# All 100 embedding tiles gathered by GpSimd, with the copies and the first layer's relus on VectorE

## What was changed

The tiles that came as single rows go to GpSimd. Table 0 becomes the first in the order of parts. VectorE copies each transposed part and each late tile to SBUF just ahead of its addition, copies the picked rows, and does both halves of the first layer's relu. ScalarE issues all 13 loads of the picked table ahead of the body and then does only the sigmoids.

```diff
-    OTHERS = [t for t in range(1, T) if t not in LATE_TABLES and t != PICK_TABLE]
-    PARTS = [(t, q) for t in OTHERS[:-4] for q in range(2)] + [(0, 0)]
-    PARTS += [(t, q) for t in OTHERS[-4:-1] for q in range(2)] + [(0, 1)]
-    PARTS += [(t, q) for t in OTHERS[-1:] for q in range(2)]
+    OTHERS = [t for t in range(T) if t not in LATE_TABLES and t != PICK_TABLE]
+    PARTS = [(t, q) for t in OTHERS for q in range(2)]
...
 @block.sync
-            sp.wait_ge(bytes_ready, 1)
-            for t, c in BY_SYNC:
...
-                        fetch_row(sp, regs[i], t, c, lo + i)
...
 @block.gpsimd
-            gp.wait_ge(next_steps, 4)
-            gather(1, 0, next_row[:, :], gathered[part_of(1, 0)])
+            gp.wait_ge(next_steps, 3)
+            gather(0, 2, next_row[:, :], gathered[part_of(0, 2)])
...
 @block.vector
             for i, (_, q) in enumerate(PARTS):
-                dve.wait_ge(copied, i + 1)
+                dve.wait_ge(turned, i + 1)
+                if i >= SLOTS:
+                    dve.wait_ge(used, i - SLOTS + 1)
+                nc.vector.tensor_copy(emb_t[:, i % SLOTS, :], turn[i % 2][:, 0:HW]).then_inc(copied, 1)
...
+                if i == PICK_PARTS[1] - 1:
+                    dve.wait_ge(hot_used, BLOCKS)
+                    nc.vector.tensor_copy(pick_t[:, :], pick_bank[:, :]).then_inc(pick_copied, 1)
...
-            def relu_h1_high(c):
-                dve.wait_ge(h1_high_done, c + 1)
-                nc.vector.tensor_scalar(h1[:, 1, chunk(c)], first_chunk(1, c), b1_col[:, 1:2], 0.0,
-                                        ALU.add, ALU.max).then_inc(h1_high_ready, 1)
+            def relu_h1(c):
+                for k, (done, ready) in enumerate([(h1_low_done, h1_low_ready), (h1_high_done, h1_high_ready)]):
+                    dve.wait_ge(done, c + 1)
+                    nc.vector.tensor_scalar(h1[:, k, chunk(c)], first_chunk(k, c), b1_col[:, k:k + 1], 0.0,
+                                            ALU.add, ALU.max).then_inc(ready, 1)
...
-            def add_tile(n):
+            def copy_and_add_tile(n):
                 c, g = divmod(n, LATE)
-                dve.wait_ge(late_copied, n + 1)
+                dve.wait_ge(late_turned, n + 1)
+                nc.vector.tensor_copy(late_t[:, n, :], late_turn(n)).then_inc(late_copied, 1)
...
 @block.scalar
-            for i in range(LAST):
-                act.wait_ge(turned, i + 1)
...
-                nc.scalar.copy(emb_t[:, i % SLOTS, :], turn[i % 2][:, 0:HW]).then_inc(copied, 1)
...
-                if i < PIECES:
-                    load_piece(act, i)
...
-                    fetch_row(act, regs.pop(0), t, c, b)
+            for i in range(PIECES):
+                load_piece(act, i)
...
             for c in range(CH):
-                copy_tile(c * LATE)
-                if c >= 1:
-                    relu_h1_low(c - 1)
-                if c >= 2:
-                    squash(c - 2)
-                copy_tile(c * LATE + 1)
-            relu_h1_low(CH - 1)
-            squash(CH - 2)
-            squash(CH - 1)
+                squash(c)
```

More of the change, by code:

```diff
@@ L7 @@
 I32 = mybir.dt.int32
-U8 = mybir.dt.uint8
 ALU = mybir.AluOpType
@@ L15 @@
 SLOTS = 6
[L16 to L19, removed]
 PICK_TABLE = 12
@@ L34, in build @@
     TILES = LATE * CH
-    ROW = D * 4
     PER = V // P
@@ L43, in build @@
     assert LATE == 2 and B == CH * P and D == P and H2 == P and KH == 2 and T * CH <= P and W1_CUTS[-1] == T
-    assert all(t == 0 for t, c in BY_SYNC + BY_SCALAR)
-    OTHERS = [t for t in range(1, T) if t not in LATE_TABLES and t != PICK_TABLE]
-    PARTS = [(t, q) for t in OTHERS[:-4] for q in range(2)] + [(0, 0)]
-    PARTS += [(t, q) for t in OTHERS[-4:-1] for q in range(2)] + [(0, 1)]
-    PARTS += [(t, q) for t in OTHERS[-1:] for q in range(2)]
+    OTHERS = [t for t in range(T) if t not in LATE_TABLES and t != PICK_TABLE]
+    PARTS = [(t, q) for t in OTHERS for q in range(2)]
     LAST = len(PARTS)
-    assert HALF == 2 and LAST == (BODY - 1) * 2 and PARTS[0][1] == 0 and PARTS[1][1] == 1
+    assert HALF == 2 and LAST == (BODY - 1) * 2 and PARTS[:2] == [(0, 0), (0, 1)]
     PICK_PARTS = (2, LAST - 8)
@@ L66, in blocks @@
         return range((i - lo) * BLOCKS // (hi - lo), (i + 1 - lo) * BLOCKS // (hi - lo)) if lo <= i < hi else range(0)
[L68 to L73, removed]
+    BODY_TILES = [tile for i in range(LAST) for tile in tiles(i)]
+    assert BODY_TILES[:2] == [(0, 0), (0, 2)]
     def part_of(t, c):
         return PARTS.index((t, c % 2))
-    def by_pool(i):
-        return sum(not rows_apart(t, c) for t, c in tiles(i))
     rows = tables.rearrange("t v d -> (t v) d")
-    row_bytes = tables.bitcast(U8).rearrange("t v d -> t (v d)")
     ctx = ExitStack()
@@ L124, in build @@
         next_neg = sb("next_neg", [P, 1])
-        next_sum = sb("next_sum", [P, 1])
         next_row = sb("next_row", [P, 1], I32)
@@ L133, in build @@
         cat_row = sb("cat_row", [T * CH, P])
-        cat_byte = sb("cat_byte", [T * CH, P], I32)
         base = sb("base", [P, T, CH], I32)
@@ L197, in build @@
         rows_ready = sem("rows_ready")
-        bytes_ready = sem("bytes_ready")
-        fetched = {tile: sem(f"fetched{tile[0]}_{tile[1]}") for tile in BY_SYNC + BY_SCALAR}
         pick_cat_loaded = sem("pick_cat_loaded")
@@ L247, in load_piece @@
                 eng.dma_start(block_rows[0:REST, PER, :], tables[PICK_TABLE, PER * P:V, :]).then_inc(blocks_loaded[i], 16)
[L249 to L257, removed]
         block = ctx.enter_context(nc.Block())
@@ L264, in _ @@
                 sp.dma_start(first_cat[:, :], cat[0:1, 0:P].rearrange("a p -> p a")).then_inc(first_loaded, 16)
-                sp.dma_start(next_cat[:, :], cat[1:2, 0:P].rearrange("a p -> p a")).then_inc(next_loaded, 16)
+                sp.dma_start(next_cat[:, :], cat[0:1, 2 * P:3 * P].rearrange("a p -> p a")).then_inc(next_loaded, 16)
             for i, loaded in enumerate(w1_loaded):
@@ L269, in _ @@
                              ).then_inc(loaded, 16)
-            sp.wait_ge(bytes_ready, 1)
-            for t, c in BY_SYNC:
-                for lo in range(0, P, REGS):
-                    regs = load_places(sp, t, c, lo)
-                    for i in range(REGS):
-                        fetch_row(sp, regs[i], t, c, lo + i)
-                    del regs
             for c in range(CH):
@@ L335, in turn_part @@
             def turn_part(i):
-                if by_pool(i):
-                    pe.wait_ge(gathered[i], 16 * by_pool(i))
+                pe.wait_ge(gathered[i], 16 * HALF)
                 if i >= 2:
@@ L340, in turn_part @@
                 for j, (t, c) in enumerate(tiles(i)):
-                    if (t, c) in fetched:
-                        pe.wait_ge(fetched[t, c], 16 * P)
                     mm = nc.tensor.transpose(turn[i % 2][:, chunk(j)], emb[:, t, c, :], ident[:, :])
@@ L495, in _ @@
             dve.wait_ge(next_steps, 2)
-            nc.vector.tensor_tensor(next_sum[:, :], next_neg[:, :], next_lim[:, :], ALU.add).then_inc(next_steps, 1)
-            dve.wait_ge(next_steps, 3)
-            nc.vector.tensor_scalar(next_row[:, :], next_sum[:, :], float(V), None, ALU.add).then_inc(next_steps, 1)
+            nc.vector.tensor_tensor(next_row[:, :], next_neg[:, :], next_lim[:, :], ALU.add).then_inc(next_steps, 1)
             dve.wait_ge(base_ready, 1)
@@ L503, in _ @@
                                     ALU.add).then_inc(rows_ready, 1)
-            nc.vector.tensor_scalar(cat_byte[:, :], cat_row[:, :], float(ROW), None, ALU.mult).then_inc(bytes_ready, 1)
             dve.wait_ge(num_turned, 1)
@@ L555, in _ @@
                         hot_block(j)
+                if i == PICK_PARTS[1] - 1:
+                    dve.wait_ge(hot_used, BLOCKS)
+                    nc.vector.tensor_copy(pick_t[:, :], pick_bank[:, :]).then_inc(pick_copied, 1)
                 if i == PICK_END:
-                    dve.wait_ge(pick_copied, 1)
                     dve.wait_ge(added, i + 1)
@@ L583, in _ @@
             for c in range(CH):
-                add_tile(c * LATE)
+                copy_and_add_tile(c * LATE)
                 if c >= 1:
-                    relu_h1_high(c - 1)
-                add_tile(c * LATE + 1)
+                    relu_h1(c - 1)
+                copy_and_add_tile(c * LATE + 1)
                 if 1 <= c < CH - 1:
                     relu_h2(c - 1)
-            relu_h1_high(CH - 1)
+            relu_h1(CH - 1)
             relu_h2(CH - 2)
@@ L611, in _ @@
             nc.scalar.activation(table_warm[:, :], ident[0:1, 0:1], ACT.Sigmoid)
-            act.wait_ge(bytes_ready, 1)
-            places = [(t, c, b) for t, c in BY_SCALAR for b in range(P)]
-            regs = []
-            for i in range(LAST):
-                act.wait_ge(turned, i + 1)
-                if i >= SLOTS:
-                    act.wait_ge(used, i - SLOTS + 1)
-                nc.scalar.copy(emb_t[:, i % SLOTS, :], turn[i % 2][:, 0:HW]).then_inc(copied, 1)
```

(22 more changed lines are left out.)

## The computation

```python
emb = jax.vmap(lambda tab, idx: tab[idx])(tables, cat_features)
emb_btd = jnp.transpose(emb, (1, 0, 2))
wide_num = jax.nn.relu(numerical @ w_wide + b_wide)
linear_output = jnp.sum(emb_btd, axis=1) + wide_num
x = jnp.concatenate([numerical, emb_btd.reshape(B, T * D)], axis=1)
x = relu(x @ W1 + b1)      # 13 + 26*128 -> 256
x = relu(x @ W2 + b2)      # 256 -> 128
dnn_output = x @ W3 + b3   # 128 -> 1
return sigmoid(dnn_output + linear_output)
```

## Where the time went without the edit

| what | value |
|---|---|
| measured time, median of 3 (lowest to highest) | 134.89 us (134.74 to 135.23) |
| time of the profiled execution | 134.6 us |
| its span | 132.8 us, TensorE's granted clock 0.997 |
| TensorE (PE) busy | 117.0 us, 88% |
| GpSimd (POOL) busy | 93.0 us, 70% |
| VectorE (DVE) busy | 61.9 us, 47% |
| ScalarE (ACT) busy | 24.1 us, 18% |
| DMA | 14.07 MB, 11245 packets |
| the chain that ended last | POOL 68%, issue 22%, DMA 4%, PE 2% |

### Its profile

How to read it: one execution, slowest core, us unless ns; L and a number is a source line. 1 busy time by engine, 2 the same in 40 slices (tenths; PEclk the granted TensorE clock), 3 DMA queues, 4 the chain that set the end, 5 groups by cost and what they waited for, 6 DMA issues and landing times.

```text
span 132.8 us, 2281 instructions
## 1 busy us (share of the span) xinstructions
PE 117.0 (88%) x476; PEld 78.6 (59%) x476; DVE 61.9 (47%) x135; ACT 24.1 (18%) x65; POOL 93.0 (70%) x106
## 2 busy tenths in 40 slices
PE   0484079999999999999999989999999999999990
PEld 0161047666666565756565556666666668879880
DVE  1410710644561777437574727464646506235540
ACT  0220111111211221202111112121212122234531
POOL 3778778777777777777777787787787787787400
PEclk9999999999999999999999999999999999999998
DMA  2999997876578897936633543633532832631301
GB/s 26 298 331 280 246 226 232 94 157 178 160 134 133 129 216 77 69 51 63 55 65 47 50 72 50 49 69 49 47 70 44 56 71 46 48 65 48 75 22 40
DMA packets 11245, 14.07 MB, mean 106 GB/s; under 512 B 3308, under 2 KB 8015, under 8 KB 11231
## 3 DMA queue, kind: packets, MB, share of 16 engines
q0 software_dynamic: 3104, 6.36, 38.2%
q1 hardware_dynamic: 4768, 3.80, 10.4%
q10 hardware_dynamic: 3359, 3.76, 10.0%
HBM read 13.65 MB, written 0.26 MB: 105 GB/s over the span
## 4 chain that ended last, share of the span: by engine, by line
POOL 68%; issue 22%; DMA 4%; PE 2%; POOLq 1%; DVE 0%; ACT 0%
POOL emb L298 68%; DMA emb<-in_L_rec_tables,row_idx 2%; DMA first_cat<-in_r_cat_features 2%; POOLq L85 1%; PE first_layer L420 1%; PE first_layer L435 1%; PE total L443 1%; ACT y L642 0%; PE turn L411 0%; PE total L430 0%; DVE first_row L481 0%; DVE first_lim L476 0%; DVE first_neg L478 0%
## 5 line engine op out<-in xcount | busy, mean ns | idle before, releaser
L298 POOL DMA_INDIRECT emb<-in_L_rec_tables,row_idx x95 | 89.6, 943 | 29.0 <-issue 29.0
L357 PE MATMUL first_layer<-emb_t,w 128*128 128x256 f32 x184 | 50.0, 396 | 0.0
L368 PE MATMUL total<-hot,block_rows 128*128 128x512 f32 (+1 forms) x98 | 49.6, 611 | 0.0
L357 PEld LDWEIGHTS first_layer<-emb_t,w 128*128 128x128 f32 x184 | 36.0, 200 | 21.0 <-issue 17.5
L549 DVE TENSOR_TENSOR emb_sum<-turn,emb_sum 128x256 f32<-128x256 f32 x44 | 18.6, 423 | 43.5 <-ACT emb_t L620 43.1
L525 DVE TENSOR_SCALAR hot<-total,row_no 128x512 f32<-128x512 f32 x49 | 35.2, 741 | 0.0
L620 ACT COPY emb_t<-turn 128x256 f32<-128x256 f32 x46 | 17.1, 372 | 90.4 <-PE turn L343 72.1
L343 PE MATMUL turn<-ident,emb 128*128 128x128 f32 x92 | 19.3, 294 | 6.6 <-DMA emb<-in_L_rec_tables,row_idx 6.5
L343 PEld LDWEIGHTS turn<-ident,emb 128*128 128x128 f32 x92 | 12.6, 148 | 14.1 <-DMA emb<-in_L_rec_tables,row_idx 10.2
L368 PEld LDWEIGHTS total<-hot,block_rows 128*128 128x128 f32 (+1 forms) x98 | 16.3, 196 | 6.4 <-issue 6.2
L420 PE MATMUL first_layer<-late_t,w 128*128 128x128 f32 x32 | 4.9, 281 | 0.0
(11 more groups left out here) (54 smaller groups left out, 37.1 us busy)
## 6 DMA issues: line engine op xcount, KB each, us to landing
emb<-in_L_rec_tables SPq DMA_DIRECT2D x256, 0.5 KB
block_rows<-in_L_rec_tables ACTq DMA_DIRECT2D x12, 256.0 KB, 6.7
w<-in_L_rec_W SPq DMA_DIRECT2D x2, 1152.0 KB, 16.3
emb<-in_L_rec_tables ACTq DMA_DIRECT2D x128, 0.5 KB
emb<-in_L_rec_tables,row_idx POOLq DMA_INDIRECT x95, 4.8
w<-in_L_rec_W SPq DMA_DIRECT2D x1, 768.0 KB, 5.8
w<-in_L_rec_W SPq DMA_DIRECT2D x1, 256.0 KB, 4.0
pick_cat<-in_r_cat_features ACTq DMA_DIRECT2D x1, 256.0 KB, 8.6
```

Of the source, the lines that this page charges most:

```text
L298: nc.gpsimd.indirect_dma_start(emb[:, t, c, :], None, rows, bass.IndirectOffsetOnAxis(ap=index, axis=0)).then_inc(landed, 16)
L357: mm = nc.tensor.matmul(first_half(k, q), w1[:, t, chunk(k)], emb_t[:, i % SLOTS, :], start=False, stop=False, skip_group_check=True)
L368: mm = nc.tensor.matmul(pick_bank[:, :], block_rows[0:n, j, :], hot[0:n, j % PICK_RING, :], start=(j == 0), stop=(j == PER))
```

## Expected

The prediction took GpSimd's chain of gathers to bound the kernel. It summed 134.89 us, 3.75 us for three more gathers and 0.4 us for a longer tail to 139.0 us, range 138.2 to 140.5 us.

## On the chip

Slower: a run takes 3.1% more time than it did.

The change makes the kernel slower: 138.79 us (median of 10 runs, 138.55 to 139.64) against 134.71 us (10 runs, 134.61 to 135.35). The ratio is 1.0307, with a 95% interval of 1.028 to 1.0334.

What follows compares the result with a forecast made beforehand.

Steps and rivals of the forecast that it cites:

- GpSimd's chain sets the time: On GpSimd's queue: gathers go out every 1.249 us, none waits for a consumer; three more add 3.75 us.
- What leaves SyncE and ScalarE was not on the path: On SyncE's and ScalarE's queues: the work taken off them was not on the path; no size given.
- VectorE keeps up in the body: VectorE's body: copies at about 0.42 us, with additions and comparisons, stay under 1.9 us in a 2.5 us period.
- The early loads of the picked table may delay the first parts, but TensorE catches up: Early in the kernel: earlier loading may delay the first parts, but TensorE has time to catch up; no size given.
- 0.4 us for a longer tail: Behind the last gather: VectorE's copies (0.3 us each) and both relus (0.35 us each) add an estimated 0.4 us.
- The way to be not slower: GpSimd's 0.30 us issue gap shrinks some 0.04 us, leaving 135.0 us; chances: faster 0.02, within half a per cent 0.03.

## Looking back

### Why the prediction was right

The main cause is shown: the three more gathers on GpSimd, at 1.25 us each. The change took the kernel from 134.71 to 138.79 us. With these gathers alone put into the kernel before it took 138.65 us; with three gathers left out of the kernel after, and all else of the change kept, 134.91 us. The second is the cleaner proof, for in the first TensorE came to the last tile 0.85 us after it had landed.

- **GpSimd's chain sets the time.** Right. No gather waits for data to be consumed, each has its place in SBUF, so GpSimd runs from the first to the last at an even 1.25 us, before and after. Three more make 3.75 us; measured were 3.95 us when added alone, and 3.88 us when taken out of the kernel after. The last gather starts at 127.72 us instead of 123.62 us.
- **What leaves SyncE and ScalarE was not on the path.** Right. The 384 single-row transfers did have a price that the prediction did not name: among the gathers issued from 30 to 90 us, the median one landed 5.6 us after its issue with them and 3.6 us without. But GpSimd does not wait for a landing before it issues the next gather, so as long as TensorE keeps up only the last gather's landing can move the end, and the rows were over by then (SyncE had issued its last at 112 us). The kernel after with three gathers left out has no single rows either, and its 134.91 us are no less than the 134.71 us of the kernel before.
- **VectorE keeps up in the body.** Right. From 40 to 60 us it was busy 14.98 us of 20, and TensorE 20.00. The copies took 0.42 us each, as said; TensorE waited 1.9 us for one of them, up to 16.7 us, and hardly for the others. They did not slow GpSimd either: 15.12 us busy of 20 in that stretch before and after. The Trainium skill, page "SBUF — State Buffer", section "Who interferes with whom", says that a VectorE instruction with at most one input in SBUF and outside its two-port modes does not contend with GpSimd; these copies read PSUM, and the unchanged 15.12 us agrees.
- **The early loads of the picked table may delay the first parts, but TensorE catches up.** Right. Gathers issued from 20 to 30 us landed after 7.1 us (median) instead of 5.3 us, but from 108 us on TensorE was waiting for gathers.
- **0.4 us for a longer tail, because VectorE has the last copies and both relus in a row.** This term was mis-sized. From the last transpose to the end of the last sigmoid the trace shows 3.69 us before and 3.73 us after, and 3.68 us with the late copies and half of the relu put back on ScalarE. The two relus in a row took 0.61 us together, from 133.12 us, and TensorE's chain shows no gap there: its first and second layer run from 132.21 to 134.27 us. That the sum came near all the same, 139.0 us against 138.79 us, is luck in this term. The prediction set out from 134.89 us and not 134.71 us; from there the kernel rose by 4.08 us, 0.33 us more than three periods, and the tail has 0.04 us of that. Another 0.24 us is the first gather's later start, because its index landed after 2.34 us instead of 2.10 us (2.29 to 2.34 us in the three traces that have the new order of parts, 2.09 to 2.16 us in the three that have the old). In the profiled execution of the kernel after the last gather also landed after 4.11 us instead of 2.68 us, and the stores behind the last sigmoid took 0.78 us less; but that execution took 139.38 us, 0.59 us above the median, so these two don't explain the median. Why that last landing varies was not settled: with the late copies on ScalarE one profiled execution shows 2.60 us, and the kernel after with three gathers left out shows 4.07 us.
- **The way to be not slower: without the single rows the 0.30 us gap behind each gather shrinks by 0.04 us.** It did not happen: 29.3 us over 96 gathers before, 30.2 us over 99 after, 0.305 us each time.

One run fits neither cause alone. With all of the change but the gathers, the three tiles still as single rows, the kernel took 136.84 us; 134.7 to 135.1 us were expected if the gathers are the cause, and about 138.5 us if VectorE's longer queue is. There gathers took up to 12.9 us to land, TensorE fell behind, and from 85 us on TensorE's own work was the chain. The parts of this change therefore don't simply add up: without the single rows that loss is gone, and the three gathers are what remains.

### What to carry to other kernels

Where one queue issues at an even pace, waits for nobody and sets the end, as here, count its instructions: each one moved onto it costs its full period (here 1.25 us), and work freed elsewhere brings nothing back. An awkward detour, such as 384 single-row transfers, can be worth its trouble when it takes work off that queue, even if it delays the queue's other transfers, as long as the engine that takes the data keeps up: in one arrangement it did not, and the kernel took 136.84 us instead of 134.70 us. A busy time of 70% does not mean that GpSimd had room: busy and issue gap together filled its time from the first gather to the last.

### What the runs showed of the hardware

- The instruction of a gather is not its transfer: 0.944 us on GpSimd at the median in every run (in most runs 0.940 to 0.948 us, with single ones up to 1.136 us), while the data landed 2.4 to 12.9 us after the issue. The Trainium skill, page "Perfetto Trace Analysis", section "Summary: the profiler window per engine type", says that the window shown for such a DMA is the making of its descriptors and leaves out the movement; the trace agrees with both numbers.
- Single-row transfers on SyncE's and ScalarE's queues slow the landing of GpSimd's gathers, from a median of 3.6 us to 5.6 us and, in one arrangement, 7.0 us, without changing GpSimd's pace: the gap behind each gather was 0.305 us in all three kernels.
- When TensorE overtook the gathers and stood waiting near the end, its granted clock fell from 1.00 to about half, the level of 1.2 GHz: 0.55 from 120 to 125 us in the kernel after, 0.50 there with the gathers added alone, where four matmuls of a part took 1.71 us on the chain instead of 0.86 us. In the kernel before it stood at 1.00 there. It came back to 0.96 to 1.00 from 125 to 130 us. In the kernel after with three gathers left out it cost little or nothing, since GpSimd set the end: runs at a mean granted clock of 0.972 to 0.974 took 134.75 to 135.37 us, and runs at 0.987 to 1.000 took 134.57 to 135.09 us. With the gathers added alone the two parts at half the clock stand in the chain, and TensorE came to the last tile 0.85 us after it had landed.
